# A decoder layer with a mixture of experts: the low planes of the down weights move from VectorE to GpSimd

## What was changed

The subtraction that makes the low plane of the down weights (128 x 256) of each of the 18 experts (two halves of the shared one, 16 routed) runs on GpSimd: three before the rows of the last batch are sent, and one ahead of each of the padding scatters 1 to 15. It has a semaphore of its own, which the loads and TensorE wait for too.

```diff
             def _(sp):
                 def load(i, a, b, c):
-                    wait(sp, split_done, 2 * (i - RAWS + 1))
+                    wait(sp, split_done, i - RAWS + 1)
+                    wait(sp, down_split, i - RAWS + 1)
...
+                def split_down(i, e):
+                    pool.wait_ge(hi_done, 2 * i + 2)
+                    pool.tensor_tensor(down[:, e, :, 1, :], down_raw[i % RAWS],
+                                       down[:, e, :, 0, :].bitcast(F32), ALU.subtract).then_inc(down_split, 1)
+
                 route_odds_power(pool, route, NB - 1)
+                split_down(0, SHARED[0])
+                split_down(1, SHARED[1])
+                split_down(2, 0)
                 route_send(pool, route, NB - 1)
                 pool.wait_ge(pads_set, 1)
                 for e in range(NE + 1):
+                    if 1 <= e < NE:
+                        split_down(2 + e, e)
                     pool.indirect_dma_start(xs_dram[:, :], bass.IndirectOffsetOnAxis(ap=pads[:, e:e + 1], axis=0),
                                             padding[:, :], None).then_inc(padded, 16)
...
                     dve.tensor_tensor(up_lo[:, e, :], up_raw[i % RAWS], up_hi[:, e, :].bitcast(F32),
                                       ALU.subtract).then_inc(split_done, 1)
-                    dve.wait_ge(hi_done, 2 * i + 2)
-                    dve.tensor_tensor(down[:, e, :, 1, :], down_raw[i % RAWS],
-                                      down[:, e, :, 0, :].bitcast(F32), ALU.subtract).then_inc(split_done, 1)
...
-                    pe.wait_ge(split_done, 2 * (half + 1))
+                    pe.wait_ge(split_done, half + 1)
...
                     pe.wait_ge(hlo_done, n + 1)
+                    pe.wait_ge(down_split, half + 1)
...
-                pe.wait_ge(split_done, 2 * NX)
+                pe.wait_ge(split_done, NX)
+                pe.wait_ge(down_split, NX)
```

More of the change, by code:

```diff
@@ L1903, in experts @@
         spread_set, table_ready = sem("spread_set"), sem("table_ready")
-        hi_done, split_done = sem("hi_done"), sem("split_done")
+        hi_done, split_done, down_split = sem("hi_done"), sem("split_done"), sem("down_split")
         ab_ready, silu_done, hid_done = sem("ab_ready"), sem("silu_done"), sem("hid_done")
```

## What the kernel has to compute

```python
logits = xf @ Wg
_, topi = jax.lax.top_k(logits, K)                       # K = 2 of E = 16
gates = jax.nn.softmax(jnp.where(mask, logits, -jnp.inf), axis=-1)
for e in range(E):
    h = jax.nn.silu(xf @ W1[e] + b1[e]) * (xf @ W11[e] + b11[e])     # 128 -> 256
    y = y + (h @ W2[e] + b2[e]) * gates[:, e, None]                  # 256 -> 128
z = jax.nn.silu(xf @ Ws1 + bs1) * (xf @ Ws11 + bs11) @ Ws2 + bs2     # shared, 128 -> 512 -> 128
```

## The kernel as it stood

| | |
|---|---|
| time, median of 3 runs | 1487.9 us (1484.02 to 1489.26) |
| profiled execution, its own time | 1489.42 us |
| its span | 1487.7 us |
| TensorE, VectorE, ScalarE, GpSimd busy over the span | 94%, 75%, 59%, 61% |
| first padding scatter starts, last one's issue ends | 1349.23, 1376.56 us |
| first read of the second stage follows the padding at | 1381.52 us |
| last matmul of the shared expert starts | 1382.40 us |
| first matmul of the second stage | 1387.98 us |

### Its profile

One profiled execution on the slowest core, in us unless ns is written; L12 is line 12 of the kernel. 1 busy time (PEld: TensorE's weight loads), 2 busy tenths in 40 slices (PEclk: granted clock), 3 DMA queues, 4 the chain that ended last, 5 costly groups with the idle time before them and its releaser, 6 DMA issues. The chain is left out here.

```text
span 1487.7 us, 29710 instructions
## 1 busy us (share of the span) xinstructions
PE 1397.3 (94%) x10219; PEld 1342.0 (90%) x10219; DVE 1113.6 (75%) x2883; ACT 876.4 (59%) x1659; POOL 913.7 (61%) x980
## 2 busy tenths in 40 slices
PE   7689999999999999999999999999999999977795
PEld 5589999999999999999999999999999999966585
DVE  5667787777777777877787877777877777759565
ACT  5556665656566656566666656565656565557353
POOL 2466566656666666666656676666666676536364
PEclk9889999999999999999999999999999999998898
DMA  4344352423323241414241514141413221116322
GB/s 125 73 113 114 81 144 56 118 65 96 93 68 117 63 138 49 135 48 122 55 133 44 150 46 122 45 117 46 117 51 96 56 81 52 37 45 177 85 64 92
DMA packets 164810, 131.20 MB, mean 88 GB/s; under 512 B 79189, under 2 KB 158822, under 8 KB 164150
## 3 DMA queue, kind: packets, MB, share of 16 engines
q1 hardware_dynamic: 160868, 123.63, 30.2%
q0 software_dynamic: 3360, 5.47, 1.1%
q10 hardware_dynamic: 434, 0.20, 0.0%
HBM read 96.08 MB, written 38.34 MB: 90 GB/s over the span
## 5 line engine op out<-in xcount | busy, mean ns | idle before, releaser
L1525 ACT CAST pT_hi<-banks 128x512 fp32r<-128x512 f32 (+1 forms) x672 | 357.2, 538 | 395.3 <-PE banks L1695 387.4
L1586 DVE TENSOR_TENSOR pT_lo<-banks,pT_hi 128x512 fp32r<-128x512 f32 (+1 forms) x576 | 354.8, 625 | 202.6 <-ACT pT_hi L1525 199.1
L1468 POOL TENSOR_SCALAR probs<-probs,row_inv 128x1408 f32<-128x1408 f32 x192 | 278.0, 1448 | 228.7 <-DVE row_inv L1639 227.2
L1461 POOL TENSOR_SCALAR bias<-mask,c_all 128x1444 f32<-128x1444 uint8 (+1 forms) x208 | 306.5, 1473 | 138.9 <-DVE nmax L1574 107.4
L1695 PE MATMUL banks<-ident,probs 128*128 128x128 f32 (+1 forms) x2304 | 366.0, 274 | 21.7 <-POOL probs_half L1470 11.2
L1727 PE MATMUL banks<-pT_hi,ctx_hi 128*128 128x256 f32 (+1 forms) x1056 | 326.4, 309 | 5.0 <-DVE ctxT_lo L1606 5.0
L1516 ACT ACTIVATE probs<-probs,nmax 128x1448 f32<-128x1448 f32 x192 | 289.6, 1508 | 56.4 <-DVE nmax L1574 54.5
L1695 PEld LDWEIGHTS banks<-ident,probs 128*128 128x128 f32 (+1 forms) x2304 | 268.8, 140 | 38.3 <-DVE pT_lo L1586 18.8
L1727 PE MATMUL banks<-pT_lo,ctx_hi 128*128 128x256 f32 (+1 forms) x1056 | 302.1, 286 | 0.0
L1727 PE MATMUL banks<-pT_hi,ctx_lo 128*128 128x256 f32 (+1 forms) x1056 | 301.8, 286 | 0.0
L1677 PE MATMUL banks<-ctxT_hi,qh 128*128 128x362 f32 (+1 forms) x832 | 240.0, 370 | 2.7 <-PEq L665 2.6
(11 more groups left out here) (334 smaller groups left out, 2071.5 us busy)
## 6 DMA issues: line engine op xcount, KB each, us to landing
mask<-mask_dram SPq DMA_DIRECT2D x192, 180.5 KB, 2.4
q_dram<-stage SPq DMA_DIRECT2D x96, 200.0 KB, 3.1
nat<-in_ctx SPq DMA_DIRECT2D x16, 704.0 KB
qh<-q_dram SPq DMA_DIRECT2D x14, 800.0 KB, 5.1
ql<-q_dram SPq DMA_DIRECT2D x14, 800.0 KB, 6.6
mask_dram<-in_mask_BxSxS_bk SPq DMA_DIRECT2D x32, 141.0 KB, 2.7
nat<-in_L_ffn_W SPq DMA_DIRECT2D x30, 128.0 KB
q_dram<-stage SPq DMA_DIRECT2D x32, 100.0 KB, 2.1
```

Of the source, the lines that this page charges most:

```text
L1461: pool.tensor_scalar(bias[(t + b) % 2][0:n, 0:SK], masks[s][0:n, :], MASKED, c_all[0:n, b, t:t + 1], ALU.mult, ALU.add).then_inc(bias_read ...
L1468: pool.tensor_scalar(prob(j)[0:n, 0:FIRST], prob(j)[0:n, 0:FIRST], rinv[0:n, s:s + 1], 1.0, ALU.mult, ALU.mult)
L1525: act.copy(pT_hi[tslot(b, j)][:, 0:w], banks[:, T_BANK + j % 2, 0:w]).then_inc(turned_hi, 1)
L1586: dve.tensor_tensor(p_lo, turn, p_hi.bitcast(F32), ALU.subtract).then_inc(turned_lo, 1)
```

## Forecast, written ahead of the run

The prediction took GpSimd's queue of padding scatters to set the end: 1487.9 us before, plus 4.5 for the later landing, plus 1 for loads waiting on GpSimd, gives 1493.4 us, range 1488 to 1498.5.

## Measured

Change in run time: +0.67%.

The kernel became slower: 1496.72 us median (1495.16 to 1498.75) against 1487.9, ratio 1.0067 with a 95% interval of 1.0046 to 1.0087. That is 8.8 us by the medians.

A forecast was written before the change was run, and what follows sets the result against it.

The forecast's parts named there:

- The padding scatters set the end, not VectorE: Where the change acts, the ending chain runs through GpSimd's padding scatters from 1349.23 us; SyncE reads slots after the last lands.
- The scatters may begin about 1 us sooner: Three of VectorE's 18 removed subtractions stand ahead of the last batch's addresses, so the padding scatters may start about 1 us earlier.
- 15 x 0.73 us: Between the padding scatters on GpSimd: 15 added subtractions at an estimated 0.73 us each, 11.0 us, not all of it counting.
- 2.05 to 2.1 us: On GpSimd's queue: time for one padding scatter, about 1.3 us unhindered, together with its added subtraction.
- 3 to 4.5 us: At the last padding scatter: with less backlog it lands this long after its issue, near 1386 us, some 4.5 us later than before.
- The loop of loads, 1 us: Weight loads wait for GpSimd's subtraction three places earlier; a loop of about 6 us just fills three GpSimd rounds; 1 us added.
- The rest of VectorE's relief was beside the path: Of 18 subtractions of about 0.41 us taken off VectorE, all but three were held not to shorten the path.

## Afterwards

### Why the prediction was right in its direction and range, and what it missed

The prediction was 1493.4 us, slower, with a range of 1488 to 1498.5; measured were 1496.72. The direction held, the time lies in the range, and the loss is 8.8 us where 5.5 were forecast. That the number is this near is in part luck: of the terms below, two that the prediction left at nothing or little, a loss of 5.0 us and a gain of 6.4, nearly cancel.

**Main cause.** GpSimd's subtractions block VectorE's. After the change VectorE's 128x512 subtractions took 0.97 us on average instead of 0.68. With GpSimd's subtraction replaced by fills of the same length that read no SBUF, and all else as changed, they went back to 0.68, and the last padding scatter landed 54.3 us into the stage instead of 59.4 (51.1 before): 5.1 of the 8.35 us lost there. The 5.1 us come from one trace of each kernel; the medians differ by 2.3 us (1496.72 and 1494.43), and part of the gain came through TensorE's clock, as said below. The Trainium skill, in "SBUF — State Buffer", section "Who interferes with whom", says that a VectorE instruction with two SBUF inputs contends with a GpSimd instruction that reads SBUF, but not with one that only writes it. The traces agree: 0.56 and 0.68 us beside fills, up to 10.96 us beside subtractions. Fills did hold up some of VectorE's small operations that read one tile (1.46 us instead of 0.27); why isn't shown.

By the first read of the slots, counted from GpSimd's first instruction of the stage, the runs add up in this order. VectorE without its 18 subtractions, GpSimd's fills behind the scatters, and loads that wait for nothing on GpSimd: 52.15 to 45.8, a gain of 6.4 us. The same fills placed between the scatters: 45.8 to 53.7, a loss of 7.9. Loads that wait for GpSimd (3 raw buffers instead of 13): 1.8. GpSimd reading SBUF, subtractions instead of fills: 5.0. Together 60.5, as measured after the change. The shares depend on the order: with the subtractions in place, freeing the loads brought nothing (1498.69 us), though at a lower clock of TensorE (0.50 from 32 to 36 us into the stage, 0.98 after the change). They also hold what TensorE's clock did: from 28 to 32 us into the stage it was granted 0.50 after the change, 0.88 with fills, and 1.00 with fills and free loads.

**"The padding scatters set the end, not VectorE": half right.** Before the change the chain that ended last ran through them. After it the chain ran through the units of the shared expert from about 1348 to 1380 us, and GpSimd waited 3.7 us for ScalarE there.

**"The scatters may begin about 1 us sooner": failed as made.** They began 0.7 us later in the stage (19.55 us instead of 18.88). With fills in place of the subtractions and 13 raw buffers, so that no load waits for GpSimd, they began 1.3 us sooner (17.6 us; with the fills alone 19.1), so the relief was there; a VectorE subtraction that stood 2.58 us beside three GpSimd ones, and later loads, took it back.

**"15 x 0.73 us" for the added subtractions and "2.05 to 2.1 us" for a scatter with its subtraction: right for GpSimd alone.** A subtraction took about 0.78 us, and with fills and free loads a round of scatter and fills took 2.08. In the changed kernel a round was 2.42 ((38.57 - 1.05 - 0.96 - 0.30) / 15): the waits for ScalarE, 3.7 us in all, are most of the difference.

**The landing "3 to 4.5 us" after the last issue: mis-sized.** The spaced scatters landed 1.3 us after the end of the last issue, where before the change it took 4.9. That gave back 3.6 us and kept the loss inside the range, though the issue ended 11.9 us later in the stage, not 6.

**"The loop of loads, 1 us": about right, but only once GpSimd no longer reads SBUF** (1.8 us there, none before).

**"The rest of VectorE's relief was beside the path": wrong.** With VectorE's 18 subtractions gone, their low planes left out, GpSimd's fills behind the scatters and loads that wait for nothing on GpSimd, the first slot read came 6.4 us sooner than before the change, and the kernel took 1483.91 us, 0.42% below before. How much of that is VectorE's relief and how much the loads isn't shown, nor why the 17 scatters in a row took 23.5 us there instead of 27.3.

### What to carry to other kernels

Before work moves from VectorE to GpSimd, look at what VectorE runs at that moment: here it had two operands in SBUF while GpSimd's work read SBUF, and the two ran in turn and not beside each other; 15 GpSimd subtractions in a row held VectorE for their whole length. An in-order queue that ends in transfers somebody waits for is a bad place for extra work: with the same 0.8 us pieces between the scatters the first slot read came 7.9 us later than with them behind. To tell one engine holding up another from the time that a queue itself takes, replace the moved instruction by one of the same length that only writes, and look at what else of the other engine stays long.

### What the runs showed of the hardware that was not expected

- VectorE's wait doesn't end with the GpSimd instruction that runs when it arrives. With GpSimd's subtractions moved behind the scatters, one 128x400 subtraction of VectorE stood 10.96 us in the traced execution, to the end of 15 GpSimd subtractions in a row; in the changed kernel one of 128x512 stood 2.58 us beside three. The Trainium skill ("SBUF — State Buffer", section "SBUF: two separate sides") calls the shared port pair an exclusive lock, held for the whole instruction; here the other engine did not get its turn between instructions either.
- GpSimd lost little: its subtraction took 0.71 to 0.72 us on average in that row of 15, while VectorE stood, 0.72 to 0.85 us in the changed kernel, and 1.11 us at most.
- How long the last scatter takes to land isn't set by how closely the scatters are packed. Before the change 17 of them issued in 27.3 us left 4.9 us from the last issue's end to landing, and spread over 38.6 us, 1.3; but issued in 23.5 us, with the fills behind them, they had landed within 3.6 us, when SyncE came to look (1373.76 and 1377.33 us). What held up the last ones before the change isn't shown.
